# Later loads of the low-rank factor, warm-up products in three groups, and narrow filter products for every tile

## The chip, the cores and the metric

The kernel runs on 1 core of one Trainium2 chip. The metric is the device time of one execution in microseconds (us). Three runs of the kernel before took 339.78, 340.41 and 340.23 us, with a median of 340.23 us.

## What is computed

The reference takes x (32 sequences, 64 features, 1024 positions), a length for each sequence, the parameters of a state-space layer and those of a linear layer with a gated low-rank addition:

```
A = -exp(log_A_real) + 1j * A_imag;  dtA = A * exp(log_dt)
K[h, l] = 2 * real(sum_n C[h, n] * (exp(dtA) - 1) / A * exp(dtA * l))      # a filter for each feature
mask[b, l] = l < length[b];  u = x * mask
y = causal_convolution(u, K) + u * D;  y = y * mask
scores = y @ gate_w.T + gate_b                                             # 4 scores for each row
rank = the one of (8, 16, 32, 64) whose score is largest
out = x + y @ W.T + b + (y @ A[:rank].T) @ B[:, :rank].T
```

y is handled as 2048 rows of 1024 positions. W is 1024 x 1024, A is 64 x 1024, B is 1024 x 64, gate_w is 4 x 1024.

## The kernel before

The 64 features are worked through in 16 tiles of 4 features. With 32 sequences a tile has 128 rows (feature, sequence). A value that fp16 would round too coarsely is held as two fp16 parts (x_hi and x_lo, y_hi and y_lo, w_hi and w_lo, two parts of each filter), and a product of two such values is made of three products of TensorE.

**The filters.** For a group g of four features, `multiply_ramp`, `wrap_phases` and `finish_waves` (VectorE, with sines and exponentials of ScalarE) make 64 damped waves at 32 coarse and at 32 fine positions. `weigh_waves` weighs the coarse ones with the complex coefficients. `sum_waves(g)` (line 517) sums them over the waves on TensorE into the tile k_sums, as coarse by fine positions. Up to group 3 (constant `APART = 4`) it makes, for each of the four features, a product with 32 stationary and 32 moving columns (line 523, `tile_position`), and each lands in its own 32 partitions of k_sums. From group 4 on it makes one product of 128 by 128 columns (line 526), which crosses all four features, and of which only the four blocks on the diagonal are used. `take_kernels(g)` (VectorE) scales k_sums into the tile kern, by one instruction up to group 3 and by four (one for each block) from group 4 on, and splits kern into k_parts. SyncE writes k_parts to a scratch tensor in HBM by four stores of 4 KB (`store_kernels`), waits until they have landed, and reads them back as Toeplitz matrices by two loads of 1 MB each (`load_toep`: semaphore k_out[0] ahead of the first, k_out[1] ahead of the second).

**The main work.** `convolve(t, u)` (TensorE, line 553) multiplies the Toeplitz blocks of a tile with x, by 24 products for each of the four features h. VectorE takes the result out of PSUM as y (`take_y`), ScalarE and VectorE split y. `linear` (line 576) multiplies y with the 1092 columns of W, A and gate_w in three column groups, by 24 products in each group. `multiply_z` (line 597) adds the low-rank part and the bias. In the loop, TensorE runs `convolve(t)`, `sum_squares(t + 1)`, `sum_reach(t + 1)`, and then `linear(t - 1)`, inside which `sum_waves(t + 2)` and `turn_z(t - 1)` (a transpose into z_turned) stand between the second and the third column group. `sum_waves` of the groups 0 and 1 stands in the start, that of the groups 2 and 3 inside `convolve(1)` and `convolve(2)`, that of the groups 4 to 15 inside `linear` of the tiles 1 to 12.

**The start.** Nothing is convolved before the first filters have gone through HBM. On TensorE ten products of ones, `warm_up`, stand ahead of the first convolution: 4 behind `sum_waves(1)` and 6 behind `sum_squares(1)`. Their result is not used. The weights are split once at the start. For this ScalarE sums the squares of W (`square_w`). VectorE adds these up in `sum_w` (instruction w_square, line 879), TensorE sums them over the partitions in `sum_weights`, which stands in `convolve(0)` ahead of its last feature, h = 3. VectorE then makes w_scale from them in `scale_w`. ScalarE's `split_w` (w_hi) and VectorE's `split_w` (w_lo) wait for w_scale. Ahead of `sum_w` VectorE waits for the loads of gate_bias and of the lengths:

```
            weigh_re(2, 0)
            dve.wait_ge(gate_in, 16)
            dve.wait_ge(mask_set, 1)
            ...
            sum_w()
            weigh_im(2)
            weigh_sum(2)
            take_y(0, 0, 0)
            scale_w()
```

**The order of the loads.** All DMAs are issued by SyncE, in the order in which its program has them, on one hardware queue. gate_bias, b_raw and bias_raw (B and the bias) are issued at the lines 320 to 325. A wait in this program holds back all that stands behind it.

Of the kernel before, what the change touches and what calls it, by code (L numbers as in the profile page):

```python
# [17 lines left out]
P = 128  # L18
# [12 lines left out]
KROW = P + LENGTH  # L31
WARM_UP = (4, 6)
APART = 4
HALF = RMAX
# [14 lines left out]
def later(t, n):  # L49

    return not isinstance(t, int) or t >= n
# [7 lines left out]
def kern_steps(g):  # L59

    return 2 * g if isinstance(g, int) and g < APART else 5 * g - 3 * APART

# [6 lines left out]
def build(nc, x_rows, x_cols, lengths, rates, coefs, skip, weights, bias, lora_b, gate_b, scratch, out):  # L69
    with ExitStack() as ctx:  # L70
# [186 lines left out]
        def _(sp):  # L257
# [60 lines left out]
            load_x(1, 1)  # L318
            sp.dma_start(len_i[:], lengths.partition_broadcast(P)).then_inc(len_in, 16)
            sp.dma_start(gate_bias[:], gate_b.partition_broadcast(P)).then_inc(gate_in, 16)  # L320
            sp.dma_start(b_raw[:], lora_b).then_inc(b_in, 16)
            sp.wait_ge(bias_zeroed, 1)
            sp.dma_start(bias_raw[0:HALF], lora_b[0:HALF]).then_inc(bias_in, 16)
            for row in (HALF, LAST):
                sp.dma_start(bias_raw[row:row + 1], bias.partition_broadcast(1)).then_inc(bias_in, 16)
            sp.wait_ge(pad_out, 16)
            store_kernels(0)
            load_toep(0, 0)
            store_kernels(1)
            load_toep(1, 1)  # L330
            load_x(2, 0)
# [176 lines left out]
        def _(pe):  # L508
# [7 lines left out]
            def sum_waves(g, r):  # L516
                pe.wait_ge(mode_set, g + 1)
                if later(g, 1):
                    pe.wait_ge(k_split, g)
                    pe.wait_ge(y_scale_set, 3 * g - 2)  # L520
                if isinstance(g, int) and g < APART:
                    for h in range(HT):
                        mm = pe.matmul(k_sums[STEP * h:STEP * (h + 1), 0:STEP], mode[:, h], wave[:, r, 0, h],
                                       start=True, stop=True, tile_position=(0, STEP * h))
                else:
                    mm = pe.matmul(k_sums[:, 0:P], mode[:], wave[:, r, 0], start=True, stop=True)  # L526
                mm.then_inc(k_summed, 1)
# [114 lines left out]
            sum_waves(0, 0)  # L642
            sum_reach(0)
            swap_waves(1, 1)
            sum_waves(1, 1)
            warm_up(WARM_UP[0])
            sum_reach(1)
            sum_squares(1, 1)
            warm_up(WARM_UP[1])
            convolve(0, 0)  # L650
# [15 lines left out]
        def _(dve):  # L666
# [123 lines left out]
            def weigh_im(g):  # L790
                if later(g, APART):
                    dve.wait_ge(swap_in, 32 * g - 32 * (APART - 1))
                    swapped = swapped_sb[:]
                else:
                    dve.wait_ge(swap_done, g + 1)
                    swapped = swapped_early
                tt(mode_im[:], swapped, bc(sm["gim"][:, features(g)], 2, [P, HT, STEP]), ALU.mult)\
                    .then_inc(mode_chain, 1)
# [10 lines left out]
            def take_kernels(g):  # L809

                dve.wait_ge(k_summed, g + 1)
                if isinstance(g, int) and g < APART:
                    stt(kern[:], k_sums[:, 0:STEP], k_scale[:, group(g)], skip_wide[:, g], ALU.mult, ALU.add)\
                        .then_inc(kern_chain, 1)
                else:
                    for j in range(HT):
                        rows = slice(STEP * j, STEP * (j + 1))
                        skipped = skip_wide[rows, group(g)].rearrange("p g c -> p (g c)")
                        stt(kern[rows], k_sum[rows, j], k_scale[rows, group(g)], skipped, ALU.mult, ALU.add)\
                            .then_inc(kern_chain, 1)  # L820
                if later(g, 1):
# [315 lines left out]
```

## Time and profile before

| | |
|---|---|
| median of 3 runs | 340.23 us |
| the profiled execution, its own time | 341.2 us |
| its span, first to last instruction | 339.4 us |
| TensorE matmul, busy | 310.1 us (91%) |
| VectorE, busy | 215.2 us (63%) |
| ScalarE, busy | 158.8 us (47%) |
| DMA, mean over the span | 193 GB/s |
| TensorE's share of the chain that ended last | 79% |
| VectorE's share of it | 13% |
| DMA's share of it | 4% |

The span is what the trace covers. The profiled execution took 1.8 us longer than its span, and its own time lies 1.0 us above the median of the runs. The chain of work that ended last is followed back from the last instruction, so its shares say which engine the time hangs on, while a busy share alone does not.

### The profile page before, as it was taken

Reading aid. Unit: us, or ns where it says so; the run is one execution under the profiler, and the core shown is the slowest. Engines: PE = TensorE matmul, PEld = TensorE weight load, DVE = VectorE, ACT = ScalarE, POOL = GpSimd, SP = SyncE. Lnnn points to the kernel's source line nnn. Section 1 sums busy time; section 2 is a strip of 40 time slices with the busy share of each in tenths; the row PEclk is TensorE's granted clock in tenths of the full one; section 3 lists DMA queues with packets and bytes.
Section 4 is the critical chain, followed back from the end, with each engine's and each line's share of the span. In section 5 each row is a group of like instructions: output and inputs, shape, how many; then the busy total and the mean of one; then the engine's idle time right before and its main releaser. Section 6 shows DMA issues by size and latency. Waiting matters only on the chain.

```text
span 339.4 us, 8175 instructions
## 1 busy us (share of the span) xinstructions
PE 310.1 (91%) x2908; PEld 233.9 (69%) x2908; DVE 215.2 (63%) x763; ACT 158.8 (47%) x321; POOL 3.7 (1%) x20
## 2 busy tenths in 40 slices
PE   0147998979999999999999999999999999999996
PEld 0024975846868696868777786869686877868664
DVE  7985679886666758576666666674867465433232
ACT  3996498468254444628272644445372422201000
POOL 4000000000000000000000000000000000000000
PEclk9999999997999999999999999999999999999999
DMA  7937956156845757382918375574829192813011
GB/s 261 412 110 242 323 171 253 41 179 230 281 164 184 260 171 273 112 317 85 324 71 277 143 237 204 183 258 143 299 86 350 67 297 94 308 67 124 2 62 62
DMA packets 33201, 65.58 MB, mean 193 GB/s; under 512 B 7386, under 2 KB 9562, under 8 KB 33180
## 3 DMA queue, kind: packets, MB, share of 16 engines
q1 hardware_dynamic: 33180, 65.30, 55.7%
q8 instruction: 14, 0.23, 0.3%
q14 instruction: 7, 0.06, 0.0%
HBM read 55.81 MB, written 8.68 MB: 190 GB/s over the span
## 4 chain that ended last, share of the span: by engine, by line
PE 79%; DVE 13%; DMA 4%; issue 2%; ACT 2%; DVEq 0%; SPq 0%
PE lin L576 48%; PE conv L553 26%; PE lin L597 4%; DVE w_lo L683 2%; DMA toep<-kernels 2%; DMA kernels<-k_parts 1%; ACT w_hi L432 1%; DVE y_lo L1004 1%; PE k_sums L526 1%; DVE y L683 1%; DMA rate<-rates 1%; DVE res L683 1%; PE z_turned L586 1%; DVE ex_p L683 1%; DVE sm_n L683 0%
## 5 line engine op out<-in xcount | busy, mean ns | idle before, releaser
L576 PE MATMUL lin<-w_hi,y_hi 128*128 128x364 f16 x384 | 122.6, 319 | 0.1
L576 PE MATMUL lin<-w_hi,y_lo 128*128 128x364 f16 x384 | 122.4, 319 | 0.0
L576 PE MATMUL lin<-w_lo,y_hi 128*128 128x364 f16 x384 | 122.2, 318 | 0.0
L553 PE MATMUL conv<-x_hi,toep 128*128 128x256 f16 (+7 forms) x1024 | 103.9, 229 | 3.2 <-DMA toep<-kernels 2.2
L553 PE MATMUL conv<-x_lo,toep 128*128 128x256 f16 (+7 forms) x512 | 96.4, 228 | 0.0
L553 PEld LDWEIGHTS conv<-x_hi,toep 128*128 128x128 f16 x1024 | 80.3, 99 | 8.5 <-DVE x_lo L867 4.4
L576 PEld LDWEIGHTS lin<-w_hi,y_lo 128*128 128x128 f16 x384 | 37.4, 97 | 22.4 <-issue 0.3
L683 DVE SCALAR_TENSOR_TENSOR y<-conv,y_scale,mask 128x256 f32<-128x256 f32 x64 | 28.0, 479 | 38.9 <-PE conv L553 38.8
L438 ACT ACTIVATE y_hi<-y 128x1024 f16<-128x1024 f32 x16 | 16.9, 1056 | 76.3 <-DVE y L683 76.3
L576 PEld LDWEIGHTS lin<-w_hi,y_hi 128*128 128x128 f16 x384 | 37.5, 98 | 20.8 <-issue 0.5
L576 PEld LDWEIGHTS lin<-w_lo,y_hi 128*128 128x128 f16 x384 | 37.6, 98 | 20.4 <-issue 0.3
L553 PEld LDWEIGHTS conv<-x_lo,toep 128*128 128x128 f16 x512 | 49.2, 99 | 1.0
L683 DVE SCALAR_TENSOR_TENSOR res<-lin,unscale,res 128x364 f32<-128x364 f32 (+1 forms) x48 | 24.6, 567 | 35.9 <-PE lin L597 35.9
L444 ACT ACTIVATE z_parts<-z_turned 128x128 fp32r<-128x128 f32 x16 | 4.4, 278 | 78.0 <-PE z_turned L586 78.0
L399 ACT ACTIVATE damp<-ramp,decay 128x32 f32<-128x32 f32 x128 | 28.7, 308 | 0.2
L1004 DVE TENSOR_TENSOR y_lo<-y,y_hi 128x1024 f16<-128x1024 f32 x16 | 19.5, 1220 | 3.0 <-ACT y_hi L438 2.9
L867 DVE SCALAR_TENSOR_TENSOR x_lo<-xc,x_scale,x_hi 128x1024 f16<-128x1024 f32 x16 | 20.4, 1275 | 0.0
L683 DVE SCALAR_TENSOR_TENSOR kern<-k_sums,k_scale,skip_wide 32x32 f32<-32x32 f32 (+1 forms) x52 | 12.8, 247 | 11.8 <-PE k_sums L526 10.6
L420 ACT ACTIVATE x_hi<-xc,x_scale 128x1024 f16<-128x1024 f32 x16 | 18.1, 1134 | 0.4 <-issue 0.4
L411 ACT ACTIVATE x_squares<-xc 128x1024 bf16<-128x1024 f32 x16 | 16.7, 1043 | 3.3 <-DMA xc<-x_cols 3.3
L399 ACT ACT_TABLE_LOAD x13 | 16.7, 1283 | 1.0 <-issue 0.8
L597 PE MATMUL lin<-b_hi,z_parts 128*128 128x364 f32 (+1 forms) x48 | 16.9, 362 | 0.1
(158 smaller groups left out, 270.8 us busy)
## 6 DMA issues: line engine op xcount, KB each, us to landing
toep<-kernels SPq DMA_DIRECT2D x32, 1024.0 KB, 8.0
xc<-x_cols SPq DMA_DIRECT2D x16, 512.0 KB, 3.8
res<-x_rows SPq DMA_DIRECT2D x16, 512.0 KB, 9.5
out<-res SPq DMA_DIRECT2D x15, 512.0 KB, 2.8
w_raw<-weights SPq DMA_DIRECT2D x4, 1092.0 KB, 8.4
kernels<-k_parts SPq DMA_DIRECT2D x64, 4.0 KB, 1.4
swapped<-wave SPq DMA_DIRECT2D x24, 32.0 KB, 2.4
b_raw<-lora_b SPq DMA_DIRECT2D x1, 512.0 KB, 15.1
```

Source lines behind the costliest of these rows:

```text
L399: ins = act.activation(damp[:, r, s, h], ramp[:], ACT.Exp, scale=decay[:, s, of])
L411: act.activation(x_squares[:], xc[:, u].rearrange("p h i b -> p (h i b)"), ACT.Square, accum_out=x_energy[:, u:u + 1]).then_inc(x_energy_s ...
L420: act.activation(x_hi[:, u], xc[:, u].rearrange("p h i b -> p h (i b)"), ACT.Copy, scale=x_scale[:, u:u + 1]).then_inc(x_hi_set, 1)
L432: act.activation(w_hi[:, k], w_raw[:, k], ACT.Copy, scale=w_scale[:]).then_inc(w_hi_set, 1)
L438: act.activation(y_hi[:, u], y[:].rearrange("p i h b -> p i (h b)"), ACT.Copy).then_inc(y_hi_set, 1)
L444: act.activation(z_parts[:], z_turned[:, 0:P], ACT.Copy).then_inc(z_hi_set, 1)
L553: mm = pe.matmul(conv[h // 2][:, h % 2, d:BLOCKS], toep[:, u, h, part, d * P:(d + 1) * P], x[:, u, h, 0:n], start=(d == 0 and part == 0 an ...
L576: mm = pe.matmul(lin[c][:, 0:CH], first[:, u, k], second[:, k, c * CH:(c + 1) * CH], start=(k == 0 and first is y_hi and second is w_hi), ...
L597: mm = pe.matmul(lin[c][:, 0:w], z[:], b[:, c * CH:c * CH + w], start=False, stop=True, skip_group_check=True)
L683: return dve.scalar_tensor_tensor(out=o, in0=a, scalar=scalar, in1=b, op0=op0, op1=op1)
L867: dve.scalar_tensor_tensor(out=x_lo[:, u].rearrange("p h n -> p (h n)"), in0=xc[:, u].rearrange("p h i b -> p (h i b)"), scalar=x_scale[:, ...
L1004: tt(y_lo[:, u], y[:].rearrange("p i h b -> p i (h b)"), y_hi[:, u], ALU.subtract).then_inc(y_lo_set, 1)
```

## The change

The loads of gate_bias, b_raw and bias_raw are issued behind the stores and the Toeplitz loads of the tiles 0 and 1. The warm-up has 13 products in three groups: 4 behind `sum_reach(0)`, 4 behind `sum_waves(1)`, 5 behind `sum_squares(1)`. The four narrow products of `sum_waves`, and the one scaling instruction of `take_kernels` that belongs to them, are used for every group of features, and `APART` is gone.

```diff
-WARM_UP = (4, 6)
-APART = 4
+WARM_UP = (4, 4, 5)
...
 def kern_steps(g):
 
-    return 2 * g if isinstance(g, int) and g < APART else 5 * g - 3 * APART
+    return 2 * g
...
             load_x(1, 1)
             sp.dma_start(len_i[:], lengths.partition_broadcast(P)).then_inc(len_in, 16)
+            sp.wait_ge(pad_out, 16)
+            store_kernels(0)
+            load_toep(0, 0)
+            store_kernels(1)
+            load_toep(1, 1)
             sp.dma_start(gate_bias[:], gate_b.partition_broadcast(P)).then_inc(gate_in, 16)
             sp.dma_start(b_raw[:], lora_b).then_inc(b_in, 16)
             sp.wait_ge(bias_zeroed, 1)
             sp.dma_start(bias_raw[0:HALF], lora_b[0:HALF]).then_inc(bias_in, 16)
             for row in (HALF, LAST):
                 sp.dma_start(bias_raw[row:row + 1], bias.partition_broadcast(1)).then_inc(bias_in, 16)
-            sp.wait_ge(pad_out, 16)
-            store_kernels(0)
-            load_toep(0, 0)
-            store_kernels(1)
-            load_toep(1, 1)
...
-                if isinstance(g, int) and g < APART:
-                    for h in range(HT):
-                        mm = pe.matmul(k_sums[STEP * h:STEP * (h + 1), 0:STEP], mode[:, h], wave[:, r, 0, h],
-                                       start=True, stop=True, tile_position=(0, STEP * h))
-                else:
-                    mm = pe.matmul(k_sums[:, 0:P], mode[:], wave[:, r, 0], start=True, stop=True)
+                for h in range(HT):
+                    mm = pe.matmul(k_sums[STEP * h:STEP * (h + 1), 0:STEP], mode[:, h], wave[:, r, 0, h],
+                                   start=True, stop=True, tile_position=(0, STEP * h))
...
             sum_waves(0, 0)
             sum_reach(0)
+            warm_up(WARM_UP[0])
             swap_waves(1, 1)
             sum_waves(1, 1)
-            warm_up(WARM_UP[0])
+            warm_up(WARM_UP[1])
             sum_reach(1)
             sum_squares(1, 1)
-            warm_up(WARM_UP[1])
+            warm_up(WARM_UP[2])
...
-                if isinstance(g, int) and g < APART:
-                    stt(kern[:], k_sums[:, 0:STEP], k_scale[:, group(g)], skip_wide[:, g], ALU.mult, ALU.add)\
-                        .then_inc(kern_chain, 1)
-                else:
-                    for j in range(HT):
-                        rows = slice(STEP * j, STEP * (j + 1))
-                        skipped = skip_wide[rows, group(g)].rearrange("p g c -> p (g c)")
-                        stt(kern[rows], k_sum[rows, j], k_scale[rows, group(g)], skipped, ALU.mult, ALU.add)\
-                            .then_inc(kern_chain, 1)
+                skipped = skip_wide[:, group(g)].rearrange("p g c -> p (g c)")
+                stt(kern[:], k_sums[:, 0:STEP], k_scale[:, group(g)], skipped, ALU.mult, ALU.add).then_inc(kern_chain, 1)
```

Two places show what moved. The first is SyncE's queue in the start, from the lengths (len_i) to the first load of x for the tile 2. Before:

```order
L319 DMA len_i<-lengths 128x32
L320 DMA gate_bias<-gate_b 128x4
L321 DMA b_raw<-lora_b 128x1024
L323 DMA bias_raw<-lora_b 64x1024 [waits bias_zeroed]
L325 DMA bias_raw<-bias 1x1024 x2
L286 DMA kernels<-k_parts 32x2x32 [waits k_split,pad_out]
L286 DMA kernels<-k_parts 32x2x32 x3
L276 DMA toep<-kernels 128x4x1024 [waits k_out0]
L276 DMA toep<-kernels 128x4x1024 [waits k_out1]
L286 DMA kernels<-k_parts 32x2x32 [waits k_split]
```

With the change:

```order
L318 DMA len_i<-lengths 128x32
L285 DMA kernels<-k_parts 32x2x32 [waits k_split,pad_out]
L285 DMA kernels<-k_parts 32x2x32 x3
L275 DMA toep<-kernels 128x4x1024 [waits k_out0]
L275 DMA toep<-kernels 128x4x1024 [waits k_out1]
L285 DMA kernels<-k_parts 32x2x32 [waits k_split]
L285 DMA kernels<-k_parts 32x2x32 x3
L275 DMA toep<-kernels 128x4x1024 [waits k_out0]
L275 DMA toep<-kernels 128x4x1024 [waits k_out1]
L324 DMA gate_bias<-gate_b 128x4
L325 DMA b_raw<-lora_b 128x1024
L327 DMA bias_raw<-lora_b 64x1024 [waits bias_zeroed]
```

The five loads of gate_bias, b_raw and bias_raw went from ahead of the first stores to behind the Toeplitz loads of the tile 1.

The second place is VectorE's program around the wait for gate_bias (gate_in), which has the same order before and with the change. With the change it reads:

```order
L857 SCALAR_TENSOR_TENSOR x_lo<-xc,x_scale,x_hi 128x1024 [waits x_hi_set]
L778 TENSOR_TENSOR wave<-damp,phase 128x256 [waits k_summed,trig_set,damp_set]
L784 TENSOR_TENSOR mode_re<-wave,sm_gre 128x128 [waits k_summed,wave_set]
L869 TENSOR_REDUCE w_square<-w_squares 128x1 [waits w_squares_set,mask_set,gate_in]
L794 TENSOR_TENSOR mode_im<-z_turned,sm_gim 128x128 [waits swap_done]
L799 TENSOR_TENSOR mode<-mode_re,mode_im 128x128 [waits mode_chain]
L680 SCALAR_TENSOR_TENSOR y<-conv,y_scale,mask 128x8x32 [waits conv_done,y_scale_set]
L680 SCALAR_TENSOR_TENSOR y<-conv,y_scale,mask 128x8x32
L874 TENSOR_SCALAR w_size<-sums 128x1 [waits w_sum_done]
```

Nothing moved on VectorE, but the load that gate_in counts did, on SyncE.

## Rows read from the trace of the kernel before

**Rows 1.** Chain of waits, places behind 76 us: start, duration, what (us).

```profile
76.90 5.38 PE lin L576 x24
...
282.19 0.22 PE k_sums L526 x2
...
287.15 6.12 PE conv L553 x96
...
300.83 3.70 PE lin L576 x24
```

**Rows 2.** The same view in the start, 18 to 46 us.

```profile
23.86 6.11 DMA toep<-kernels
...
30.11 5.92 PE conv L553 x48
...
38.91 1.58 ACT w_hi L432 x2
```

**Rows 3.** SyncE's issues in order of time: start, time of issuing, count.

```profile
18.60 1.75 SPq L286 DMA_DIRECT2D kernels<-k_parts  x4
...
24.86 2.03 SPq L286 DMA_DIRECT2D kernels<-k_parts  x4
```

**Rows 4.** DMA issues of the page: count, KB each, median us from issue to landing.

```profile
kernels<-k_parts SPq DMA_DIRECT2D x64, 4.0 KB, 1.4
...
len_i<-lengths SPq DMA_DIRECT2D x1, 16.0 KB, 12.8
gate_bias<-gate_b SPq DMA_DIRECT2D x1, 2.0 KB, 13.0
```

**Rows 5.** The second Toeplitz load of tile 0, by its tile.

```profile
L276 SPq DMA_DIRECT2D toep<-kernels x1: 507/507/507, 24.3 to 24.3; - x1
...
DMA to landing us min/median/max: 8.2/8.2/8.2
```

**Rows 6.** The stores of tile 1 issued at 24.9 and 25.4 us, by their tile.

```profile
DMA to landing us min/median/max: 7.5/7.5/7.6
```

**Rows 7.** The second Toeplitz load of tile 1, by its tile.

```profile
L276 SPq DMA_DIRECT2D toep<-kernels x1: 507/507/507, 33.4 to 33.4; - x1
...
DMA to landing us min/median/max: 9.4/9.4/9.4
```

**Rows 8.** VectorE in order of time, 31 to 38 us; brackets: idle before, and releaser.

```profile
31.08 0.16 DVE L879 TENSOR_REDUCE w_square<-w_squares 128x1 bf16<-128x4 f32 x1 [0.48 <-ACT w_lo L426]
36.47 0.29 DVE L797 TENSOR_TENSOR mode_im<-z_turned,sm_gim 128x128 f32<-128x128 f32 x1 [5.23 <-PE z_turned L513]
...
38.01 0.16 DVE L884 TENSOR_SCALAR w_size<-sums 128x1 f32<-128x1 f32 x1
```

**Rows 9.** TensorE in order of time, places between 21 and 77 us.

```profile
21.36 0.80 PE L513 MATMUL z_turned<-wave,swap 128*128 128x128 f32 x2 [2.51 <-DVE wave L781]
...
25.20 2.72 PE L635 MATMUL lin<-ones 128*128 128x512 bf16 x6
...
37.80 0.16 PE L539 MATMUL sums<-w_square,ones 128*128 128x1 bf16 x1
...
58.45 0.28 PE L553 MATMUL conv<-x_hi,toep 128*128 128x256 f16 x1 [1.01 <-DVE x_lo L867]
...
76.57 0.33 PE L586 MATMUL z_turned<-ident,z_open 128*128 128x128 f32 x1 [1.96 <-DVE z_open L1027]
```

**Rows 10.** Stretch 78 to 79 us: busy time of PE, PEld, DVE, ACT, POOL; PEclk; DMA.

```profile
78.00:79.00 1.00, 1.00 (x5) 0.54 (x4) 0.87 (x5) 1.00 (x1) 0.00 (x0) 0.50 1.05 410
```

**Rows 11.** TensorE in order of time around the narrow products of group 3.

```profile
59.94 0.18 PE L553 MATMUL conv<-x_lo,toep 128*128 128x32 f16 x1
59.96 0.18 PE L553 MATMUL conv<-x_hi,toep 128*128 128x32 f16 x1
60.07 0.27 PE L523 MATMUL k_sums<-wave,mode 128*32 128x32 f32 x8
60.27 0.28 PE L553 MATMUL conv<-x_hi,toep 128*128 128x256 f16 x1
```

More of the change, by code:

```diff
@@ L790, in weigh_im @@
             def weigh_im(g):
-                if later(g, APART):
-                    dve.wait_ge(swap_in, 32 * g - 32 * (APART - 1))
+                if later(g, 4):
+                    dve.wait_ge(swap_in, 32 * g - 96)
                     swapped = swapped_sb[:]
```

## The prediction

> **What bounds the kernel now.** I read the chain of waits first. Late in the run nearly all of it is TensorE: 96 convolution products in 6.12 us, 24 of `linear` in 3.70 us, and the sum of a filter group in 0.22 us, with no gap between them [rows 1]. Whatever TensorE does there longer or shorter goes into the time one for one. In the start the chain is another one. The filters go through HBM, the first convolution begins at 30.11 us, and behind its third feature the scale of W is made, so that ScalarE's `split_w` begins at 38.91 us [rows 2]. From there VectorE (splitting W and y, then the small steps of the first tiles) sets the pace until it releases the transpose at 76.57 us, for which TensorE waited 1.96 us [rows 9]. What delays w_scale therefore delays the end by the same amount, unless one of the waits behind it takes it up.
>
> TensorE has some room in that stretch: it waits 1.01 us for x_lo at 58.45 us [rows 9]. Its clock is the other thing to see. The first 48 convolution products took 5.92 us [rows 2], while 96 take 6.12 us later [rows 1], so they ran at the lower of the two levels (1.2 GHz and not 2.4 GHz), which cost 3.0 us. After the idle time before 76.57 us the granted clock fell to 0.50 [rows 10], and 24 products of `linear` took 5.38 us and not 3.70 us [rows 1], which cost 1.7 us.
>
> **Part 1: the later loads.** At first they help. The second store of k_parts was issued at about 19.0 us [rows 3], but it had landed only by 23.86 us, when the first Toeplitz load was issued [rows 2], because b_raw and bias_raw were ahead of it in the queue. A store of 4 KB lands in 1.4 us at the median [rows 4]. With nothing large ahead, the first pair has landed at 20.4 us and the second (last store issued at 19.9 us) at 21.3 us. SyncE has issued all four by 20.35 us [rows 3]. The Toeplitz loads of the tile 0 are then issued at about 20.5 and 21.3 us and land after 6.1 us [rows 2] and 8.2 us [rows 5], at 26.6 and 29.5 us. This is 3 us earlier than before. The stores of the tile 1 are still issued from 24.86 us on, since VectorE makes the filters no sooner [rows 3]. They landed at 25.4 + 7.5 = 32.9 us [rows 6], 0.3 us behind the second Toeplitz load (24.4 + 8.2 = 32.6 us), though they are only 4 KB each. This row is the one that decides the case: a small transfer lands when the large one ahead of it has. With the change they land at 29.9 us.
>
> Now comes the price. gate_bias stands behind both Toeplitz loads of the tile 1. These are issued at 29.9 and 30.4 us. The second takes between 8.2 us [rows 5] and 9.4 us [rows 7], so it lands between 38.6 and 39.8 us; I take the middle, 39.2 us. gate_bias, issued at 30.9 us, lands behind it: at least 0.3 us (as the stores did) and at most 1.4 us later (the time that a small transfer takes by itself [rows 4]). I take 0.7 us, by which gate_bias (7.37 + 13.0) landed behind len_i (6.86 + 12.8) [rows 4]. This gives 39.9 us, between 38.9 and 41.2 us.
>
> VectorE waits for gate_bias ahead of w_square. Before, this wait was over long before w_square began at 31.08 us [rows 8]. With the change w_square, mode_im, mode and y of the tile 0 are all queued behind it. TensorE needs w_square in `sum_weights`, ahead of the feature h = 3, and the whole of `convolve(1)` stands behind that. From mode_im to w_size VectorE took 1.5 us [rows 8], from there to the start of w_hi 0.9 us [rows 2, 8], and w_square adds 0.1 us: 2.5 us in all. w_hi then begins at 42.4 us, against 38.91 us. **Term 1: +3.5 us**, with ends of +2.5 and +4.8 us.
>
> The Trainium skill, page "DMA: Bandwidth & Descriptors", section "Queues, rings and completion order", says that each engine takes its descriptors in ring order, but that completion is not strictly first-in first-out over a queue. Rows 6 and 7 agree with the first half; by the second half alone gate_bias could come early, which is the first rival below.
>
> b_raw and bias_raw are first read by ScalarE behind the split of W, so their landing near 42 us costs nothing. The loads of x for the tiles 2 and 3 keep their place behind Toeplitz loads and five short issues, and are not read before the split of W either.
>
> **Part 2: the warm-up.** The four new products (0.45 us each, 2.72 / 6 [rows 9]) fill 1.8 us from about 18.7 us on. `swap_waves(1)` began at 21.36 us after 2.51 us of idle time [rows 9], so they fit and cost nothing. The last five end at 25.2 + 2.3 = 27.5 us, behind the landing of the first Toeplitz load (26.6 us). The convolution begins at 27.5 us, 2.6 us earlier and without the gap. Even at the lower level, its three features are done by 27.5 + 5.9 + 0.4 + 1.5 = 35.3 us, and TensorE then stands still until w_square at about 40.1 us. So this gain is lost in the wait. The idle time of 4.8 us or more is longer than that before 76.57 us, so I expect the clock at its lower level again for h = 3 and part of `convolve(1)`, which costs TensorE 1.7 to 3.0 us (the two costs above). TensorE's room there is 1.01 us, plus what `sum_weights` comes earlier against w_hi: 1.1 us before (37.80 against 38.91 us [rows 2, 9]), 2.3 us with the change, so 2.2 us in all. **Term 2: +0.2 us**, with ends of 0 and +0.8 us.
>
> **Part 3: the narrow products.** In the loop the wide sum costs TensorE 0.22 us [rows 1]. Four narrow ones stand at 60.07 us with nothing to wait for: from the last product ahead (59.96) to the next one (60.27) 0.31 us pass, where the products of 32 columns otherwise follow each other by 0.02 us [rows 11]. So they cost 0.29 us, 0.07 us more. That holds for the groups 5 to 15; group 4's sum stands where TensorE waits for z_open anyway. **Term 3:** 11 x 0.07 = **+0.8 us**. The ends are 0 and 11 x 0.16 = 1.8 us: the latter if the 0.27 us of the eight records and the 0.11 us ahead of them [rows 11] count in full. VectorE has three instructions less for each tile, but in the loop TensorE waits for none of it, so I count nothing for that.
>
> The Trainium skill, page "TensorEngine Tiling (Array Packing)", section "Tiling Modes", says that changing the tiling mode drains TensorE, and this speaks against the change; the 0.11 us ahead of the narrow products agrees. The same page's section "Overview" has up to a fourfold speedup for 32 columns, which would make the sum of a group cost a quarter; the third rival is that case.
>
> **The sum.** 3.5 + 0.2 + 0.8 = +4.5 us. The profiled execution took 341.2 us (span 339.4 us) and would take 345.7 us. Against the median of 340.23 us, the forecast is **344.7 us**.
>
> **The rivals.** First, **gate_bias comes early**, faster. A small load passes the Toeplitz loads. For this speaks only that it is small; against it speak the stores, which took 7.5 us behind such loads [rows 6]. The start would then gain what TensorE gains: 2.6 us with the clock as before, and up to 5.6 us with it at its upper level from the outset. In the middle it is 4.1 us, and with term 3 the time is 340.2 - 4.1 + 0.8 = 336.9 us. The point from which it decides: the time is below the one before if gate_bias lands before 38.9 - 2.5 - 0.8 = 35.6 us. Chance 0.11.
>
> Second, **the clock stays low** through h = 3 and all of `convolve(1)`, slower. TensorE loses 1.5 + 6.1 = 7.6 us there, has room for 2.2 us and becomes the bound in VectorE's place: 340.2 + 3.5 + 5.4 + 0.8 = 349.9 us. Against it speaks that the level rose after 5.9 us of convolution in the start [rows 2]. Chance 0.05.
>
> Third, **the narrow products run side by side** and the sum costs 0.06 us: 11 x 0.16 = 1.8 us are gained where I count 0.8 us lost, and the time is 342.1 us. Against it speak rows 11. Chance 0.05.
>
> Fourth, gate_bias lands at about 35.6 us and everything cancels: 340.2 us. Chance 0.03.
>
> **How the numbers follow.** My forecast has the remaining 0.76. Its low end is 2.5 us, less 1.7 us if TensorE's shorter wait before 76.57 us lets it keep its clock there: 341.0 us. Its high end is 4.8 + 0.8 + 1.8 = 7.4 us: 347.6 us, rounded up to 348 us. The range from 341.0 to 348.0 us leaves out the first, second and fourth rival, 0.19. About 0.2% is what a measurement of this kernel can tell from no change. Faster 0.11, the same 0.03, slower 0.86.
>
> **What would show it.** Term 1: w_square begins at 39 to 41 us after a wait on the DMA of gate_bias, and w_hi 2.3 us behind it. Part 2: the first convolution begins at 27 to 28 us, and TensorE stands still before h = 3 for some 5 us. Term 3: the period of a tile in the loop grows by 0.07 us. The prediction is wrong if w_square begins before 36 us, if the first Toeplitz load is not issued before 22 us, or if the clock's level behind h = 3 makes TensorE and not VectorE the last to be waited for at 77 us.

## The result and the profile after

The changed kernel took 345.58 us (median of 4 runs, 344.05 to 346.17), the kernel before 340.0 us beside it (338.04 to 340.41). The ratio is 1.0172, with a 95% interval from 1.0127 to 1.0216: slower by 5.8 us, with 4.3 to 7.3 us as ends. The forecast was 344.7 us, 4.5 us slower. A second comparison with more runs, told below, gave 1.0187 (1.015 to 1.0224). One run of e4 (350.02 us) and one of the kernel before beside e5 to e8 (342.38 us) were in a slower state and are left out of medians and ratios.

The profiled execution took 344.05 us, with a span of 342.3 us against 339.4 us. It is the shortest of its runs, while the profiled execution before was the longest of its own. Part of this section is about why.

SyncE's issues in order of time (start, time of issuing) answer to [rows 3]:

```profile
18.59 1.77 SPq L285 DMA_DIRECT2D kernels<-k_parts  x4
20.46 1.33 SPq L275 DMA_DIRECT2D toep<-kernels  x2
24.73 1.81 SPq L285 DMA_DIRECT2D kernels<-k_parts  x4
29.54 0.95 SPq L275 DMA_DIRECT2D toep<-kernels  x2
30.53 0.50 SPq L324 DMA_DIRECT2D gate_bias<-gate_b  x1
```

The first Toeplitz load goes out at 20.46 us and not at 23.86 us [rows 2]. The first stores do not move, since k_parts is not there earlier. gate_bias goes out at 30.53 us, directly behind the Toeplitz loads of tile 1. VectorE's rows in order of time, with the idle time ahead of them in brackets, show what it meets there. They answer to [rows 8]:

```profile
39.75 0.16 DVE L869 TENSOR_REDUCE w_square<-w_squares 128x1 bf16<-128x4 f32 x1 [9.16 <-DMA gate_bias<-gate_b]
...
41.13 0.15 DVE L874 TENSOR_SCALAR w_size<-sums 128x1 f32<-128x1 f32 x1
```

VectorE stands still for 9.16 us, until 2 KB have landed. The chain of waits (start, duration) has the transfer as its own piece, and it goes on from there to the transpose of tile 1, which answers to [rows 2] and [rows 9]:

```profile
30.53 9.20 DMA gate_bias<-gate_b
...
42.02 2.01 ACT w_hi L431 x2
...
79.68 0.33 PE z_turned L582
80.01 3.70 PE lin L572 x24
```

w_hi begins 3.11 us later than before (42.02 against 38.91 us), and the transpose starts 3.11 us later too (79.68 against 76.57 us): VectorE's chain carried the delay through unchanged. The last row is different from [rows 1]: 24 products of `linear` took 3.70 us here and 5.38 us before. In this execution the clock did not fall behind that transpose, and that gave 1.68 us back.

TensorE in order of time:

```profile
39.97 0.19 PE L535 MATMUL sums<-w_square,ones 128*128 128x1 bf16 x1 [7.63 <-DVE w_square L869]
...
42.98 0.34 PE L521 MATMUL k_sums<-wave,mode 128*32 128x32 f32 x8
...
61.55 0.28 PE L549 MATMUL conv<-x_hi,toep 128*128 128x256 f16 x1 [0.38 <-DVE x_lo L857]
```

and the stretches 38 to 40, 42 to 44 and 44 to 46 us (busy time of PE, PEld, DVE, ACT and POOL, then PEclk, DMA share and GB/s):

```profile
38.00:40.00 2.00, 0.03 (x1) 0.04 (x2) 0.25 (x2) 0.00 (x0) 0.00 (x0) 0.50 1.01 346
...
42.00:44.00 2.00, 2.00 (x27) 1.73 (x26) 1.38 (x7) 1.98 (x2) 0.00 (x0) 0.55 0.86 297
44.00:46.00 2.00, 2.00 (x33) 1.96 (x31) 1.83 (x6) 2.00 (x3) 0.00 (x0) 1.00 0.10 29
```

TensorE idles for 7.63 us ahead of `sum_weights`. Its granted clock is at the half level (1.2 GHz) when work comes back, and at the full level (2.4 GHz) from 44 us on. The wait for x_lo at 61.55 us is 0.38 us long, where it was 1.01 us [rows 9]: TensorE's room was nearly used up, but it did not become the bound.

The last term is read in the loop, again from the chain of waits:

```profile
271.29 6.12 PE conv L549 x96
...
284.87 0.20 PE k_sums L521 x8
285.07 0.26 PE z_turned L582
285.33 3.70 PE lin L572 x24
...
289.96 6.12 PE conv L549 x96
```

The period of a tile is 289.96 - 271.29 = 18.67 us. In the kernel before, the same view has:

```profile
212.99 6.12 PE conv L553 x96
...
226.57 0.22 PE k_sums L526 x2
226.79 0.11 PE z_turned L586
...
231.53 6.12 PE conv L553 x96
```

Its period is 231.53 - 212.99 = 18.54 us. The 0.13 us more are not in the sum itself (0.20 us against 0.22 us). They are in the transpose behind it, 0.26 us here and 0.11 us behind the wide sum. Over the 11 tiles that have such a sum in TensorE's chain that is 1.4 us.

So the two traces add up: 3.11 + 11 x 0.13 - 1.68 = 2.9 us, the difference of the spans. The difference of the medians is 5.6 us, and the experiments show where most of the rest is.

### The profile page after: what moved, and what is told of

Read it like the earlier page. It is cut to its first block, busy times and chain, and to the rows that moved or that the text cites. A ratio compares the mean times of both kernels' runs of the same rounds, so it can differ in the third digit from the quotient of the medians.

```text
span 342.3 us, 8249 instructions
## 1 busy us (share of the span) xinstructions
PE 309.5 (90%) x2983; PEld 230.8 (67%) x2983; DVE 206.4 (60%) x727; ACT 158.9 (46%) x321; POOL 3.7 (1%) x20
## 4 chain that ended last, share of the span: by engine, by line
PE 76%; DVE 14%; DMA 5%; issue 2%; ACT 2%; SPq 0%; DVEq 0%
PE lin L572 47%; PE conv L549 23%; PE lin L593 4%; DMA gate_bias<-gate_b 3%; DVE w_lo L680 2%; DMA kernels<-k_parts 1%; ACT w_hi L431 1%; PE z_turned L582 1%; DVE y_lo L994 1%; DVE y L680 1%; DVE x_lo L857 1%; PE k_sums L521 1%; DMA rate<-rates 1%; DVE res L680 1%; DVE ex_p L680 1%
## 5 line engine op out<-in xcount | busy, mean ns | idle before, releaser
L549 PE MATMUL conv<-x_hi,toep 128*128 128x256 f16 (+7 forms) x1024 | 102.8, 227 | 0.4 <-DVE x_lo L857 0.4
L572 PEld LDWEIGHTS lin<-w_hi,y_hi 128*128 128x128 f16 x384 | 37.9, 99 | 20.5 <-issue 0.4
```

Of the source, the lines that this page charges most:

```text
L549: mm = pe.matmul(conv[h // 2][:, h % 2, d:BLOCKS], toep[:, u, h, part, d * P:(d + 1) * P], x[:, u, h, 0:n], start=(d == 0 and part == 0 an ...
L572: mm = pe.matmul(lin[c][:, 0:CH], first[:, u, k], second[:, k, c * CH:(c + 1) * CH], start=(k == 0 and first is y_hi and second is w_hi), ...
```

## The experiments

Theory A: VectorE's wait for gate_bias, held up behind the Toeplitz loads, costs the time, and the narrow products 1.4 us more. Theory B in the first four runs: the wait is harmless, and the level of TensorE's clock with the narrow products is what costs. The later runs have rivals of their own. All ratios are against the kernel before on the same chip.

**e1_gate_first.** The changed kernel, gate_bias alone issued early again (the cut between the two parts is marked with dots):

```diff
             sp.dma_start(len_i[:], lengths.partition_broadcast(P)).then_inc(len_in, 16)
+            sp.dma_start(gate_bias[:], gate_b.partition_broadcast(P)).then_inc(gate_in, 16)
             sp.wait_ge(pad_out, 16)
...
             load_toep(1, 1)
-            sp.dma_start(gate_bias[:], gate_b.partition_broadcast(P)).then_inc(gate_in, 16)
```

> The changed kernel with the load of gate_bias alone issued ahead of the first stores again; the other late loads, the warm-up and the narrow products stay. Theory A (the wait for gate_bias behind the Toeplitz loads of the tile 1 is what costs the time): w_square begins near 31.1 us as in the kernel before, w_hi near 33.5 to 36 us, and the time is 3 to 5 us below the kernel before, 336 to 338 us, the narrow products included. Theory B (the wait is not what counts; the low level of TensorE's clock and the narrow products make the kernel slower): the time stays within 1 us of the changed kernel, 344 to 346 us.

Measured: 337.29 us (336.13 to 340.02), ratio 0.9959 (0.993 to 0.9989). VectorE's row and, in the same view of TensorE, what binds next:

```profile
31.11 0.16 DVE L869 TENSOR_REDUCE w_square<-w_squares 128x1 bf16<-128x4 f32 x1 [0.49 <-ACT w_lo L425]
```

```profile
39.90 0.28 PE L549 MATMUL conv<-x_hi,toep 128*128 128x256 f16 x1 [0.81 <-DMA toep<-kernels]
...
71.78 0.33 PE L582 MATMUL z_turned<-ident,z_open 128*128 128x128 f32 x1 [2.04 <-DVE z_open L1017]
```

w_square waits for nothing but the squares, and the transpose of tile 1 starts at 71.78 us, 7.9 us earlier than in the changed kernel. One load of 2 KB in another place turns a slower kernel into a faster one. Theory B is out. The gain against the kernel before, 1.4 us, is less than the 3 to 5 us expected. TensorE now waits 0.81 us for the second Toeplitz load of tile 1, and the kernel before is itself faster in its runs here (median 338.6 us) than in its profiled one (341.2 us).

**e2_wait_late.** The order of the loads as in the change, VectorE's wait moved to where gate_bias is read:

```diff
             weigh_re(2, 0)
-            dve.wait_ge(gate_in, 16)
             dve.wait_ge(mask_set, 1)
...
+            dve.wait_ge(gate_in, 16)
             pick_rank(0, 0)
```

> The changed kernel with its order of loads as it is, but VectorE's wait for gate_bias moved down to the first pick_rank, where gate_bias is first read. Theory A: the load still lands near 39.7 us, but nothing waits for it, so the time is that of the run with gate_bias issued first, within 0.7 us, 336 to 338 us. Theory B: no change against the changed kernel, 344 to 346 us.

Measured: 337.54 us (335.75 to 338.7), ratio 0.9955 (0.9928 to 0.9983), the same as e1. The load was as late as in the change; by its tile:

```profile
L324 SPq DMA_DIRECT2D gate_bias<-gate_b x1: 504/504/504, 30.6 to 30.6; - x1
...
DMA to landing us min/median/max: 9.3/9.3/9.3
```

It landed at 39.9 us, and nobody waited for it. So the late landing costs nothing by itself. It costs together with the wait's place ahead of `sum_w`.

**e3_narrow_only.** The kernel before with the narrow products for every group (the parts of the change in `sum_waves`, `take_kernels`, `kern_steps`) and nothing else.

> The kernel before with the narrow products for every group alone (loads and warm-up as before). In the trace of the changed kernel the period of a tile is 18.67 us against 18.54 us. Theory A: the period is 18.67 us here too and the time grows by 11 x 0.13 = 1.4 us, 0.4%, to 341.5 us. Theory B (the longer period comes from the other parts of the change): the time stays within 0.3 us of the kernel before.

Measured: 340.94 us (339.48 to 342.84), ratio 1.0061 (1.0031 to 1.0091), that is 2.1 us with ends of 1.0 and 3.1 us. The chain of waits in the loop has the changed kernel's period, 232.40 - 213.73 = 18.67 us:

```profile
213.73 6.12 PE conv L549 x96
...
227.31 0.20 PE k_sums L521 x8
227.51 0.26 PE z_turned L582
...
232.40 6.12 PE conv L549 x96
```

1.4 us lie inside the interval, and the period shows them directly. Theory A holds.

**e4_late_loads_only.** The kernel before with the late loads alone (the part of the change in SyncE's program).

> The kernel before with the late loads alone (gate_bias among them; warm-up of 4 and 6 products, wide products). Theory A: w_square begins near 39.7 us and w_hi near 42.0 us; the time grows by 3.1 us, up to 1.7 us more or less by the level of TensorE's clock, to 343.2 us (341.5 to 345). Theory B (the wait is harmless by itself): within 1 us of the kernel before.

Measured: 344.24 us (342.86 to 344.74), ratio 1.0145 (1.0104 to 1.0187), 4.9 us slower and inside what theory A gave. Theory B is out. VectorE has the same wait as in the whole change, without the new warm-up:

```profile
39.65 0.16 DVE L879 TENSOR_REDUCE w_square<-w_squares 128x1 bf16<-128x4 f32 x1 [9.03 <-DMA gate_bias<-gate_b]
```

The late loads alone cost more than the 3.1 us of the traces. The next run's trace says why.

**e5_narrow_behind_transpose.** e3 with two calls changed over:

```diff
                     if c == 0:
+                        turn_z(t)
                         if g is not None:
                             sum_waves(g, 1 - u)
-                        turn_z(t)
```

> The run with the narrow products alone, with sum_waves put behind turn_z inside linear. In that run the narrow products take 0.20 us and the transpose behind them 0.26 us, where the wide sum takes 0.22 us and the transpose 0.11 us. Theory A (the narrow products cost what stands behind them: the stationary operand of the next product, here the 32-bit one of the transpose, is not loaded under them): with a 16-bit product of linear behind them, the transpose is back at 0.11 us, the sum costs about 0.29 us as between convolution products, and the period of a tile is 18.61 us. Theory B (the 0.26 us belong to the transpose wherever it stands next to narrow products): the period stays at 18.67 us or above.

Measured: 340.57 us, ratio 1.0053 (1.0017 to 1.0089). The chain of waits in the loop:

```profile
211.01 6.12 PE conv L549 x96
...
224.59 0.11 PE z_turned L582
224.69 0.20 PE k_sums L521 x8
224.89 3.81 PE lin L572 x24
...
229.62 6.12 PE conv L549 x96
```

The period is 18.61 us. The transpose is back at 0.11 us, and the 24 products behind the narrow ones take 3.81 us and not 3.70 us. So the narrow products cost 0.20 us themselves, and the product behind them 0.11 us more than usual if it is a 16-bit one and 0.15 us more if it is the 32-bit transpose. The wide sum cost 0.22 us and nothing behind it. The period and the transpose are as theory A had them, so theory B is out here, but what makes the product behind dearer, its operand loaded late or something else, no run separates. In time the 0.06 us for each tile can't be told from e3.

The start of this trace is worth more than its loop. TensorE in order of time, then the chain of waits:

```profile
25.25 2.54 PE L631 MATMUL lin<-ones 128*128 128x512 bf16 x6
...
29.66 0.27 PE L549 MATMUL conv<-x_hi,toep 128*128 128x256 f16 x1 [1.87 <-DMA toep<-kernels]
...
73.77 0.33 PE L582 MATMUL z_turned<-ident,z_open 128*128 128x128 f32 x1 [2.23 <-DVE z_open L1017]
```

```profile
29.66 3.21 PE conv L549 x48
```

The start of e5 is that of the kernel before, with the same warm-up and the same order of loads. Yet the first 48 products took 3.21 us here and 5.92 us in the profiled execution before [rows 2]. The transpose starts at 73.77 us and not at 76.57 us.

The prediction put the 5.92 us to the lower level of the clock, since the products ran at half the pace. The recorded granted clock does not show this. In the kernel before, the stretch 32 to 34 us (columns as above) reads 1.00, as 29 to 32 us does in e5:

```profile
32.00:34.00 2.00, 2.00 (x21) 1.72 (x20) 0.00 (x0) 0.00 (x0) 0.00 (x0) 1.00 0.07 10
```

But that record does not follow the pace in the start. The products of ones take 0.45 us for 512 columns in the warm-up [rows 9] and 0.12 us for 256 columns in e9 (below), with 1.00 beside both. So the half pace is shown by the durations, and that it was the clock is the likeliest reading, not a shown one. The rows do show where the two starts part: the last six warm-up products took 2.72 us in the kernel before [rows 9] and 2.54 us in e5, so that in e5 the pace had risen before the warm-up ended. e3, whose start is the same again, took 2.72 us for them and 5.90 us for the 48. What decides it stays open.

So the kernel before has at least two starts, 2.8 us apart, though the fast one was traced only with narrow products (e5). How often each comes, the times tell in part. Of its 29 runs beside e1 to e4 none took between 338.7 and 339.6 us; 16 took 337.4 to 338.7 us and 13 took 339.6 to 340.9 us. The mean granted clock of a run splits the 13. Three (340.74 to 340.89 us) have 0.995, as the profiled execution before has, and fit its slow start. Ten (339.65 to 340.37 us) have 0.990, as the profiled execution of e2 has, where the granted clock fell twice: to 0.57 from 36 to 38 us, behind TensorE's wait for the first Toeplitz load of tile 1, and again behind the transpose. These ten may be a third form of the start. No trace of the kernel before shows it, so what it costs is open.

With gate_bias late, VectorE waits until 39.7 us whatever the first convolutions did. In the traces of the change, of e4 and of e11 the last of their products ahead of that wait began at 32.2, 33.4 and 33.1 us, and the transpose at 79.68, 79.58 and 79.70 us. So the start of the changed kernel has one length. It loses 3.1 us against the slow start and 5.9 us against the fast one (79.68 - 73.77).

**e6_best.** The kernel before, with b_raw and bias_raw behind the Toeplitz loads of tile 1, gate_bias left early, the warm-up of the change, wide products.

> The kernel before with b_raw and bias_raw loaded late, gate_bias loaded early, and the spread warm-up of 4, 4 and 5; wide products. Theory A: as the run with gate_bias issued first, which stood 1.4 us below the kernel before, less the 1.4 to 2.1 us of the narrow products: 2.8 to 3.5 us below the kernel before, period of a tile 18.54 us. Theory B (the narrow products were no burden there): within 0.7 us of the run with gate_bias issued first.

Measured: 335.66 us (334.45 to 336.99), ratio 0.9909 (0.9876 to 0.9942), 3.1 us below the kernel before and inside what theory A gave. This is what the change would have been with gate_bias left alone and the wide products kept. It beats both kernels.

**e7_best_old_warm_up.** e6 with the warm-up of the kernel before:

```diff
-WARM_UP = (4, 4, 5)
+WARM_UP = (4, 6)
...
             sum_reach(0)
-            warm_up(WARM_UP[0])
             swap_waves(1, 1)
             sum_waves(1, 1)
-            warm_up(WARM_UP[1])
+            warm_up(WARM_UP[0])
             sum_reach(1)
             sum_squares(1, 1)
-            warm_up(WARM_UP[2])
+            warm_up(WARM_UP[1])
```

> The kernel of the run e6_best with the warm-up of the kernel before (4 and 6 products). Theory A (the gain comes from the earlier Toeplitz loads alone; the first convolution then follows the warm-up without a gap in either case): the first convolution starts 0.4 us later, at 27.9 us, and the time is within 0.5 us of e6_best, since the Toeplitz loads of the tile 1 and not the first convolution set the pace behind it. Theory B (the four products behind sum_reach(0) are what brings the clock up): the first 48 convolution products take 5.9 us instead of about 3, and the time is 1.5 us or more above e6_best.

Measured: 336.49 us, ratio 0.9933 (0.9902 to 0.9965). The chain of waits of e6 and of e7:

```profile
27.51 3.97 PE conv L553 x48
```

```profile
27.94 3.77 PE conv L553 x48
```

The first convolution starts 0.43 us later, as theory A had it, and its 48 products take no longer, so theory B is out. The ratios are 0.24% apart, 0.8 us where theory A allowed 0.5 us, and their intervals overlap. The times leave it open whether the three extra products and the earlier group bring anything; the traces show only the 0.4 us of the later start.

**e8_gate_between.** The changed kernel, gate_bias issued between the Toeplitz loads of tile 0 and the stores of tile 1:

```diff
             load_toep(0, 0)
+            sp.dma_start(gate_bias[:], gate_b.partition_broadcast(P)).then_inc(gate_in, 16)
             store_kernels(1)
             load_toep(1, 1)
-            sp.dma_start(gate_bias[:], gate_b.partition_broadcast(P)).then_inc(gate_in, 16)
```

> The changed kernel with gate_bias issued behind the Toeplitz loads of the tile 0 and ahead of the stores of the tile 1. Theory A (a small load lands when the large ones ahead of it have): gate_bias lands 0.3 to 1.4 us behind the second Toeplitz load of tile 0, that is at 30 to 31 us, and not 2 us after its issue at 22 us; w_square is hardly held up, the time is that of the run with gate_bias issued first, within 0.7 us. Theory B (small loads are not held by large ones; in the changed kernel gate_bias was late because it was issued late): it lands by 24 us.

Measured: 337.52 us, ratio 0.9984 (0.9949 to 1.0019). By its tile the load was issued at 21.9 us and took 7.5 us:

```profile
L322 SPq DMA_DIRECT2D gate_bias<-gate_b x1: 549/549/549, 21.9 to 21.9; - x1
...
DMA to landing us min/median/max: 7.5/7.5/7.5
```

It landed at 29.4 us. The second Toeplitz load of tile 0, issued at 21.4 us, landed 7.7 us later, at 29.1 us. So here too the small load landed 0.3 us behind the large one ahead of it, though it was issued 8.7 us earlier than in the change, and theory B is out. Theory A had the order right, but its 30 to 31 us were a little late. The slot costs VectorE nothing: w_square began at 31.09 us. The ratio can't be told from that of e1, nor from 1.

**e9_best_filled and e10_filled_x_first.** e9 is e6 with TensorE's idle time ahead of the transpose of tile 1 filled by 14 products of ones, written to a part of z_turned that nothing reads. e10 is e9 with b_raw and bias_raw also behind the loads of x for the tiles 2 and 3.

```diff
+FILL = 14
...
+                        if isinstance(t, int) and t == 1:
+                            pe.wait_ge(z_lo_set, t)
+                            fill(FILL)
                         turn_z(t)
...
+            def fill(n):
+                for _ in range(n):
+                    pe.matmul(z_turned[:, 256:512], ones[:], bc(ones[:], 1, [P, 2, P]), start=True, stop=True)
```

> The kernel of the run e6_best with 14 products of ones (128 x 256, not used) in TensorE's idle time ahead of the transpose of tile 1. The runs of e6_best fall into two groups, near 334.7 us at a mean granted clock of 1.000 and near 336.4 us at 0.995. Theory A (the difference is the lower level of the clock behind this idle time, 1.7 us): with the idle time filled all runs are near 334.7 us, the highest below 335.5 us. Theory B (it comes from elsewhere, the start for instance): both groups stay, in like shares.

> The kernel of the run e9_best_filled with b_raw and bias_raw behind the loads of x for the tiles 2 and 3 too. In e6_best TensorE waits 0.6 us at 39.7 us for the second Toeplitz load of tile 1, which takes 9.8 us, and 7.7 us for tile 0. Theory A (this load is slow by itself, what is queued behind it does not matter): it lands after 9.8 us again and the time is within 0.3 us of e9_best_filled. Theory B (b_raw behind it slows it): it lands at least 1 us sooner and the time falls by 0.5 us or more.

Measured: e9 335.0 us, ratio 0.9901 (0.9869 to 0.9932); e10 334.92 us, ratio 0.99 (0.9864 to 0.9937). In e9 the idle time ahead of the transpose went from 2.0 us to:

```profile
69.69 1.69 PE L639 MATMUL z_turned<-ones 128*128 128x256 bf16 x14
71.81 0.33 PE L587 MATMUL z_turned<-ident,z_open 128*128 128x128 f32 x1 [0.42 <-DVE z_open L1036]
```

Yet 5 of the 12 runs of e9 took more than 335.5 us, the most that theory A allowed, and two of them 336.8 and 337.5 us. Theory A is not confirmed, and beside e6 the gain of 0.08% can't be told from none. The trace of e6 had kept its clock behind the transpose too (1.00 from 72 to 74 us), so the two traces do not test the filling either. The trace of e10, taken in the longest of its runs (span 335.1 us, against 333.0 us in e9's trace), shows another place where the clock falls. TensorE in order of time, and the stretch 38 to 40 us in the columns above:

```profile
37.13 0.27 PE L524 MATMUL k_sums<-wave,mode 128*32 128x32 f32 x8 [3.18 <-issue]
```

```profile
38.00:40.00 2.00, 2.00 (x22) 1.88 (x21) 1.97 (x5) 2.00 (x3) 0.00 (x0) 0.50 1.04 422
```

TensorE stood still for 3.18 us, until the first Toeplitz load of tile 1 was there, and the convolution behind it ran at the half level. By the tile of the two Toeplitz loads of tile 1 (the first is the minimum, the second the maximum), first in e9, then in e10:

```profile
DMA to landing us min/median/max: 6.0/7.9/9.8
```

```profile
DMA to landing us min/median/max: 7.5/8.4/9.4
```

The first load took 1.5 us longer in e10, and with it came the longer wait. In e10 the transpose of tile 1 starts at 73.88 us, 2.07 us later than in e9, which is the difference of the two spans. Whether this makes the longer runs of e9 as well stays open, since only one of its runs has a trace. The second load took 9.4 us in e10 and 9.8 us in e9, and the median times are equal. Theory B, which wanted it 1 us sooner and 0.5 us off the time, is out. Whether the first load is slower because other loads stand behind it in e10, one trace can't tell.

**e11_change_again.** The changed kernel once more, for more runs of it.

> The changed kernel once more beside the kernel before, in more runs. Theory A (3.1 us of waiting against a start at the lower clock, some 6 us against a start at the upper one, 1.4 us of narrow products): 4.5 to 7.5 us above the kernel before, 1.3% to 2.2%, with a mean of 1.7%. Theory B (the first comparison overstated it, the trace's 2.9 us of span is the whole difference): 0.7% to 1.0%.

Measured: 344.38 us (343.97 to 345.89), ratio 1.0187 (1.015 to 1.0224), that is 6.3 us with ends of 5.1 and 7.6 us. Its chain of waits:

```profile
30.55 9.21 DMA gate_bias<-gate_b
...
79.70 0.33 PE z_turned L582
80.03 5.38 PE lin L572 x24
```

The wait is the same to 0.01 us, and the transpose starts 0.02 us from where it did. What differs is the row behind it: here the clock fell, as in the kernel before [rows 1], and the execution took 345.69 us, 1.64 us more than the profiled one above. This is the 1.68 us of that row. The start of the changed kernel has one length, as the fifth experiment had it, but what follows the transpose has two forms.

## Why the prediction was right, and where it was not

**The later loads: right to within 0.4 us.** The first Toeplitz load went out at 20.46 us (20.5 in the prediction), the loads of tile 1 are one group of issues from 29.54 us on (29.9), and gate_bias went out at 30.53 us (30.9). It landed at 39.7 us; forecast was 39.9 us, between 38.9 and 41.2 us. The row that decided it was the store of 4 KB that took 7.5 us behind Toeplitz loads [rows 6]. The prediction cites from the Trainium skill, page "DMA: Bandwidth & Descriptors", section "Queues, rings and completion order", both that descriptors are taken in ring order and that completion is not strictly first-in first-out. The traces agree with the first half: in five of them (the change, e2, e4, e8, e11) 2 KB behind 1 MB landed after 7.5 to 9.3 us. Of the second half no run here shows a case.

**Term 1, the wait: its working was right, but against one execution only.** It was +3.5 us, and the two first traces have +3.11 us: the landing came 0.2 us earlier than forecast, and the way from there to w_hi was 2.3 us and not 2.5 us. e1 and e2 show that the wait is the cause, since each of two different edits that take it away brings the time back below the kernel before. What failed is the step from the trace to the median. I set the sum against the profiled execution (341.2 us) and carried the difference over to the median of 340.23 us. That execution had the start in which 48 products took 5.92 us [rows 2]. Those 3.0 us stood in my text as a cost of the clock, and I took them as fixed. The recorded granted clock there reads 1.00, so the reason is not borne out by it, and the cost itself comes and goes (3.21 us in e5, with the same start); only 3 of 29 runs of the kernel before look like its profiled one. VectorE's wait until 39.7 us swallows what the first convolutions gain or lose. So the loss in the start is 3.1 us against one traced start and 5.9 us against the other, and the measured total of 5.8 and 6.3 us lies above the 4.5 us of the sum. The range of 341.0 to 348.0 us held it, but the median of 345.58 us lies on the side of its high end. That the forecast of 344.7 us is so near to the 344.38 us of e11 is luck: the base of 340.23 us was 1.7 us above the median of the kernel before there (338.54 us), and the loss was 1.3 to 1.8 us too small. It is luck too that the sum of the three terms, 4.5 us, is that of the two traces without the clock behind the transpose (3.1 + 1.4 us): term 1 was 0.4 us too large, term 2 0.2 us, and term 3 0.6 us too small.

**Term 2, the clock behind the wait: the mechanism was there, and its price was nothing.** The granted clock was at 0.50 from 38 to 40 us, at 0.55 from 42 to 44 us and at its full level from 44 us on. The transpose was delayed by the same 3.11 us as w_hi. The wait for x_lo shrank from 1.01 us [rows 9] to 0.38 us, so TensorE did not become the bound. The term of +0.2 us was inside its own ends of 0 and 0.8 us.

**The warm-up: it fits, and its gain was lost, as the working had it.** TensorE stood still for 7.63 us ahead of `sum_weights`; I had 4.8 us or more. The first convolution began at about 27 us (27 to 28 in the prediction). What the warm-up is worth without the wait is not settled: e6 starts its convolution 0.43 us earlier than e7, and the times can't be told apart.

**Term 3, the narrow products: mis-sized, 0.8 us for 1.4 us.** I read their cost where a 16-bit convolution product stands behind them [rows 11]: 0.07 us each. In the loop it is the 32-bit transpose, and this takes 0.15 us more behind narrow products. The period grew by 0.13 us and not by 0.07 us. e5, which puts the transpose ahead of them, has a period of 18.61 us, 0.07 us more than before. The value of a spot held for that spot and not for the other. Of the drain in the Trainium skill, page "TensorEngine Tiling (Array Packing)", section "Tiling Modes", which the prediction weighed: the traces agree so far as there is a price of 0.11 to 0.15 us, which here stands in the product behind the narrow ones; they do not show that it is a drain. The speedup of up to fourfold of its section "Overview" was not seen: four narrow products took 0.20 us and the wide one 0.22 us.

**The low end.** The case that the clock keeps its level behind the transpose (-1.7 us) did occur, in the profiled execution and not in e11. But its reason fell. I had put it to a shorter wait of TensorE ahead of the transpose, and that wait was longer than before: 2.18 us where the clock stayed and 2.17 us where it fell (e11), against 1.96 us [rows 9]. What decides it stays open.

**The rivals.** The first (gate_bias early) is out by its landing, 9.2 us behind its issue, and by e8, in which it landed with the load ahead of it again. Its price was near: with gate_bias truly early (e1) the time is 337.3 us, where the rival gave 336.9 us, though the gain against the kernel before was 1.4 us and not the rival's 3.3 us. The second (clock low through h = 3 and all of `convolve(1)`) is out by the full level from 44 us on. The third (narrow products side by side) is out by the period, which grew. The fourth (everything cancels) is out by both comparisons.

## What to carry to other kernels

In every trace here that has it, a small load landed with the large one ahead of it in its queue. So the first wait that counts the small load decides where it has to be issued, and that wait may belong to an engine that does not read the data until much later. When loads are moved back, look on each engine for the first wait on their semaphores and for what is queued behind it; here it was enough to move one load of 2 KB (e1) or the wait (e2), and both turned 5.8 us lost into 1.5 us gained. A sum that is made on one profiled execution inherits its form of the start: before the cost of a slow stretch is taken as fixed, look at whether the spread of the times is as wide as that cost. And the price of a changed operation is read where the same kind of operation stands behind it.

## What was not expected of the hardware

- After the same warm-up and in the same order of work, the first 48 convolution products took 3.21 us in one execution (e5) and 5.92 us in another (before), while the recorded granted clock read 1.00 in both.
- A product behind narrow products (32 columns in their own partitions) is dearer: by 0.11 us where it is a 16-bit one, by 0.15 us where it is a 32-bit transpose. The narrow products themselves take less than the wide one that they replace.
- The second Toeplitz load of tile 1 took 9.4 to 9.9 us in twelve traces and 8.2 us in one (e5), that of tile 0 7.7 to 8.2 us, though both move 1 MB. It took 9.8 us with two large loads behind it (e9) and 9.4 us with these two issued later (e10). What makes it slower was not found.
